# The router's statistics, transposes and gate products begun while the last messages arrive

### What is the reference?

```python
xn = _layernorm(x)
x = x + gnn(xn, src, dst, edge_weight) + mix(xn)   # gnn: support = xn @ weight; messages summed by row; + b
h = _layernorm(x)
gate_logits = h @ gate_w + gate_b                  # 256 x 16
topk_vals, topk_idx = jax.lax.top_k(gate_logits, 2)
topk_w = softmax(topk_vals)
x = x + _layernorm(h + sum(topk_w * expert(h, topk_idx))) * gamma + beta
```

### What does the change do?

Each tile's statistics begin in the last turns, when the last block that can touch it has been added. The tile pairs are transposed as they are, not normalised. The gate product is taken of the raw rows; the logits are set right afterwards with (raw - mean * column sums of the gate) * rstd + gate bias. The normalised rows are made by ScalarE, 16 tiles ahead of the softmax and 9 behind the copies of the counts. Top experts are chosen in two parts, of 16 and of 9 tiles. The biases are added one part per turn in turns 1 to 5 of the last chunk. Some tiles change place in SBUF.

```diff
+EARLY = 16
+RT_AT, RL_AT, STATS_LAG = 4, 6, 4
...
+        def settled(t):
+            return (NCH - 1) * ST + CC + t - 1
...
-            for h in range(2 * TL):
+            for h in range(2 * TL - 2):
                 half_act(h)
...
+            def x2T_copy(p_):
+                a, b = pair_tiles(p_)
                 after(act, "r_transposed", p_)
                 after(act, "r_logits_product", p_ - 2)
...
+            def xn2(t):
+                A(xu(t), xt(t), ACT.Identity, scale=rstd[:, t:t + 1], bias=nmr[:, t:t + 1]).then_inc(s["r_normed"], 1)
+            x2T_copy(0)
+            half_act(2 * TL - 2)
+            half_act(2 * TL - 1)
+            for p_ in range(1, NP):
+                x2T_copy(p_)
+            act.wait_ge(s["r_moments"], 1)
+            A(rstd[:, :], mv[:, :].rearrange("p (t k) -> p t k", k=2)[:, :, 1], ACT.Sqrt, bias=eps).then_inc(s["deviation"], 1)
+            act.wait_ge(s["r_scales"], 1)
+            for t in range(EARLY):
+                xn2(t)
...
+            def row_stats(t):
+                after(dve, "message_added", settled(t))
+                v.bn_stats(stats[:, 6 * t:6 * t + 6], xa[:, t * D:(t + 1) * D]).then_inc(s["r_stats"], 1)
...
+            def moments(n):
+                if n >= STATS_LAG:
+                    aggregate(n - STATS_LAG)
+                if n >= STATS_LAG - 1:
+                    row_stats(n - STATS_LAG + 1)
...
-                if i >= TL - 2:
-                    step += tuple((at, lambda j=j: biases(j)) for at, j in (((5, 0), (9, 1), (13, 2)) if i == TL - 2 else ((5, 3), (9, 4))))
+                if 1 <= i <= len(x_parts):
+                    step += ((5, lambda j=i - 1: biases(j)),)
+                step += tuple((k, lambda n=i * U + k: moments(n - CC)) for k in range(U) if i * U + k > CC + 1)
...
-            for t in range(TT):
-                v.bn_stats(stats[:, 6 * t:6 * t + 6], xa[:, t * D:(t + 1) * D])
...
+            done = ST - CC - STATS_LAG + 1
+            for t in range(done, TT):
+                row_stats(t)
+            for t in range(done - 1, TT):
+                last = aggregate(t)
+            last.then_inc(s["r_moments"], 1)
...
+            def top_experts(half):
+                a, b = ((0, EARLY), (EARLY, TT))[half]
...
+                TTo(rows_, (bkq, bvs)[half][:, 0:n * E].rearrange("p (n e) -> p n e", e=E), MC[:, a:b, :], ALU.subtract).then_inc(s["r_logits"], 1)
...
+            def RT(p_):
+                a, b = pair_tiles(p_)
+                after(pe, "message_added", settled(b - 1))
+                after(pe, "r_xT_copied", p_ - 2)
+                for k in range(2 * (b - a)):
+                    last = tr((btr, bsort)[p_ % 2][:, k * P:(k + 1) * P], xa[:, a * D + k * P:a * D + (k + 1) * P], ident)
+                last.then_inc(s["r_transposed"], 1)
...
+            def RL(p_):
...
+                for t in range(a, b):
+                    for k in range(2):
+                        last = mm(bank[:, (t - t0) * E:(t - t0 + 1) * E], x2T[:, p_ % 2, (2 * (t - a) + k) * P:(2 * (t - a) + k + 1) * P], gws[:, k, :], start=(k == 0), stop=(k == 1))
...
                     if half is not None:
                         half_pe(half + k // HU, k % HU)
+                        p_, odd = divmod(half * HU + k - CC - RT_AT, 2)
+                        if odd == 0 and 0 <= p_:
+                            RT(p_)
+                        if odd == 0 and 0 <= p_ - (RL_AT - RT_AT) // 2:
+                            RL(p_ - (RL_AT - RT_AT) // 2)
...
-            RT(0, 0)
-            RT(1, 1)
-            for p_ in range(TT // 2 + 1):
-                RL(p_, p_ % 2, min(2, TT - 2 * p_))
-                if 2 * p_ + 4 < TT:
-                    RT(p_ + 2, p_ % 2, min(2, TT - 2 * p_ - 4))
+            for p_ in range(NP):
+                if CC + 2 * p_ + RT_AT >= ST:
+                    RT(p_)
+                if p_ >= 1 and CC + 2 * (p_ - 1) + RL_AT >= ST:
+                    RL(p_ - 1)
+            RL(NP - 1)
```

More of the change, by code:

```diff
@@ L132, in gps_layer @@
         wAs = sb("wAs", [P, 2, 4 * D], f32, cm)
+        L = sb("L", [P, SORT, P], f32, cm)
+        O = sb("O", [P, 3, 5, P], f32, cm)
+        OV = sb("OV", [P, SORT, 2, P], f32, cm)
         wms = sb("wms", [P, 2, 2, D], f32, cm)
@@ L137, in gps_layer @@
         zeros = sb("zeros", [P, 264], f32, cm)
-        L = sb("L", [P, SORT, P], f32, cm)
-        O = sb("O", [P, 3, 5, P], f32, cm)
-        OV = sb("OV", [P, SORT, 2, P], f32, cm)
         rec = sb("rec", [P, 2, P], f32, cm)
@@ L156, in gps_layer @@
         cm.close()
+        x2T = sb("x2T", [P, 2, 2 * D], f32)
+        nmr = sb("nmr", [P, TT], f32)
+        LG = sb("LG", [P, TT * E], f32)
+        V8 = sb("V8", [P, TT, 8], f32)
+        I8 = sb("I8", [P, TT, 8], u32)
         b2s = sb("b2s", [P, E, D], f32)
         b1s = sb("b1s", [P, E * 4], f32)
-        x2T = sb("x2T", [P, 2, 2 * D], f32)
-        nmr = sb("nmr", [P, TT], f32)
         gw_ = sb("gw_", [P, 2, TT], f32)
@@ L175, in gps_layer @@
         cr = ExitStack()
-        LG = sb("LG", [P, TT * E], f32, cr)
-        V8 = sb("V8", [P, TT, 8], f32, cr)
-        I8 = sb("I8", [P, TT, 8], u32, cr)
+        MC = sb("MC", [P, TT, E], f32, cr)
         IF = sb("IF", [P, 2, TT], f32, cr)
@@ L218, in gps_layer @@
                   "sort_product": SORT, "message_product": U, "message_added": 8, "mix_y_read": 1,
-                  "mix_record_used": 1, "r_xT_copied": 2, "r_logits_product": 2, "r_logits": 2,
+                  "mix_record_used": 1, "r_xT_copied": 2, "r_logits_product": 2,
                   "token_transposed": 1, "token_xT_copied": 1, "hidden_product": 2, "hT_ready": 2, "expert_product": 4, "expert_result": 2}
@@ L228, in gps_layer @@
                  "mix_scales mix_shift mix_normed mix_transposed mix_x1T mix_h_product mix_gelu mix_y_product "
-                 "mix_stats2 mix_added r_stats r_normed r_transposed r_rows_stored r_counts "
+                 "mix_stats2 mix_added r_stats r_moments r_scales r_logits r_normed r_transposed r_rows_stored r_counts "
                  "r_counts_copied r_behind r_tile_experts r_tile_onehot r_experts_product r_onehot r_onehot_rows r_sorted "
@@ L364, in _ @@
             record(TT - 1)
-            sp.wait_ge(s["r_stats"], 1)
+            after(sp, "message_added", NCH * ST - 1)
             sp.dma_start(b1s[:, :], b1).then_inc(s["expert_params_in"], 16)
@@ L587, in _ @@
                 turn_act(turn + TL, turn - KV_TURN, turn - KV_TURN - 1)
-            for h in range(2 * TL):
+            for h in range(2 * TL - 2):
                 half_act(h)
-            act.wait_ge(s["r_stats"], 2)
-            A(rstd[:, :], mv[:, :].rearrange("p (t k) -> p t k", k=2)[:, :, 1], ACT.Sqrt, bias=eps).then_inc(s["deviation"], 1)
-            def x2T_copy(p_, h, n=2):
+            def x2T_copy(p_):
+                a, b = pair_tiles(p_)
                 after(act, "r_transposed", p_)
                 after(act, "r_logits_product", p_ - 2)
[L598 to L602, removed]
+                A(x2T[:, p_ % 2, 0:(b - a) * D], (btr, bsort)[p_ % 2][:, 0:(b - a) * D], ACT.Copy).then_inc(s["r_xT_copied"], 1)
+            def xn2(t):
[10 more added lines that the diff above has]
+                xn2(t)
             act.wait_ge(s["top2_softmax"], 1)
@@ L607, in _ @@
                 A(TM[:, 8 * q:8 * q + 8, 0:PT], B[1 + q][:, 0:8 * PT].rearrange("p (b t) -> p b t", t=PT), ACT.Copy).then_inc(s["r_counts_copied"], 1)
+            for t in range(EARLY, TT):
+                xn2(t)
             for q in range(PQ):
@@ L1033, in half_step, with aggregate @@
                 return tuple((n, f) for f in out)
+            def row_stats(t):
+                after(dve, "message_added", settled(t))
+                v.bn_stats(stats[:, 6 * t:6 * t + 6], xa[:, t * D:(t + 1) * D]).then_inc(s["r_stats"], 1)
+            def aggregate(t):
+                dve.wait_ge(s["r_stats"], t + 1)
+                return v.bn_aggr(mv[:, 2 * t:2 * t + 2], stats[:, 6 * t:6 * t + 6])
+            def moments(n):
[3 more added lines that the diff above has]
+                    row_stats(n - STATS_LAG + 1)
             last_at = TL - 1
@@ L1052, in _ @@
                 step = sum((half_step(2 * i + h, at, turn) for h in range(2) for at in range(HU)), ())
-                if i >= TL - 2:
-                    step += tuple((at, lambda j=j: biases(j)) for at, j in (((5, 0), (9, 1), (13, 2)) if i == TL - 2 else ((5, 3), (9, 4))))
+                if 1 <= i <= len(x_parts):
+                    step += ((5, lambda j=i - 1: biases(j)),)
+                step += tuple((k, lambda n=i * U + k: moments(n - CC)) for k in range(U) if i * U + k > CC + 1)
                 turn_dve(turn, i, 3 * P, None, None, None, "turn" if i < last_at else None, step=step)
-            dve.drain()
-            dve.sem_inc(s["r_stats"], 1)
-            for t in range(TT):
-                v.bn_stats(stats[:, 6 * t:6 * t + 6], xa[:, t * D:(t + 1) * D])
[L1062 to L1065, removed]
```

(56 more changed lines are left out.)

### What does the profiler show before the change?

How to read it: one execution, slowest core, us unless ns; L and a number is a source line. 1 busy time by engine, 2 the same in 40 slices (tenths; PEclk the granted TensorE clock), 3 DMA queues, 4 the chain that set the end, 5 groups by cost and what they waited for, 6 DMA issues and landing times.

```text
span 1221.3 us, 20627 instructions
## 1 busy us (share of the span) xinstructions
PE 979.3 (80%) x4862; PEld 780.8 (64%) x4862; DVE 882.6 (72%) x2691; ACT 544.4 (45%) x1521; POOL 716.2 (59%) x685
## 2 busy tenths in 40 slices
PE   1798899889898789888887878875747999999920
PEld 0487677667676566665664656543726999999910
DVE  7978489788599888887786877876473544555557
ACT  0776555445455556555564444410212333333322
POOL 0000577877777887777777777770004666665636
PEclk9998999999999899899998999975557999999965
DMA  6031333333534334534446655434206777776662
GB/s 211 18 121 65 95 101 111 94 101 108 112 109 118 103 98 114 108 112 145 126 150 109 198 181 182 139 93 111 86 1 177 210 210 216 208 211 207 198 233 99
DMA packets 101317, 164.58 MB, mean 135 GB/s; under 512 B 17251, under 2 KB 69581, under 8 KB 101122
## 3 DMA queue, kind: packets, MB, share of 16 engines
q0 software_dynamic: 30720, 83.99, 26.5%
q1 hardware_dynamic: 70530, 79.81, 19.9%
HBM read 139.03 MB, written 24.72 MB: 134 GB/s over the span
## 4 chain that ended last, share of the span: by engine, by line
PE 44%; DVE 17%; POOL 11%; issue 11%; DMA 10%; DVEq 3%; ACT 2%; SPq 0%; POOLq 0%
POOL g L415 11%; PE bank L1545 10%; PE bank L1553 9%; DMA g<-support,idxw 8%; PE bank L1356 7%; PE bank L1392 6%; DVE xa L916 2%; PE bank L1332 2%; DVE sel L847 2%; PE bank L1506 2%; PE bank L1326 2%; PE bank L1536 1%; DVE O L772 1%; PE bank L1528 1%; PE bank L1498 1%
## 5 line engine op out<-in xcount | busy, mean ns | idle before, releaser
L415 POOL DMA_INDIRECT g<-support,idxw x512 | 539.9, 1055 | 286.0 <-DVE idxw L844 146.1
L1392 PE MATMUL bank<-g,sel 128*128 128x256 f32 x1024 | 326.3, 413 | 93.8 <-DMA g<-support,idxw 82.4
L1392 PEld LDWEIGHTS bank<-g,sel 128*128 128x128 f32 x1024 | 183.8, 199 | 180.8 <-DMA g<-support,idxw 130.0
L1356 PE MATMUL bank<-OV,L 128*128 128x256 f32 x832 | 244.4, 395 | 20.6 <-ACT OV L502 17.2
L916 DVE TENSOR_TENSOR xa<-xa,bank 128x256 f32 x512 | 212.3, 415 | 60.0 <-PE bank L1392 46.9
L1356 PEld LDWEIGHTS bank<-OV,L 128*128 128x128 f32 x832 | 160.9, 197 | 52.6 <-ACT OV L502 26.3
L847 DVE TENSOR_SCALAR sel<-cs,win 128x128 f32<-128x128 f32 x512 | 175.3, 357 | 8.9 <-issue 8.2
L500 ACT ACTIVATE OV<-O,wt 128x128 f32<-128x128 f32 x421 | 161.7, 390 | 30.6 <-DVE O L772 30.5
L502 ACT ACTIVATE OV<-O,eid 128x128 f32<-128x128 f32 x389 | 151.2, 389 | 0.0
L623 ACT ACTIVATE hT<-bank,b1s 128x128 f32<-128x128 f32 x256 | 73.0, 368 | 148.1 <-PE bank L1545 148.1
L1545 PEld LDWEIGHTS bank<-x2T,w1c 128*128 128x128 f32 x1024 | 126.5, 195 | 3.2
(11 more groups left out here) (237 smaller groups left out, 1266.8 us busy)
## 6 DMA issues: line engine op xcount, KB each, us to landing
w2s<-in_w SPq DMA_DIRECT2D x64, 512.0 KB, 4.3
g<-support,idxw POOLq DMA_INDIRECT x512, 3.1
w1s<-in_w SPq DMA_DIRECT2D x16, 512.0 KB, 4.3
mr<-mixrec SPq DMA_DIRECT2D x25, 256.0 KB
w1s<-y_rows SPq DMA_DIRECT2D x4, 1024.0 KB, 9.9
mixrec<-qT SPq DMA_DIRECT2D x25, 128.0 KB, 1.9
xn<-u SPq DMA_DIRECT2D x5, 640.0 KB, 3.8
mixrec<-xr SPq DMA_DIRECT2D x12, 256.0 KB, 2.1
```

What stands on the lines that cost most here:

```text
L415: pool.indirect_dma_start(out=g[:, j, :], out_offset=None, in_=support[:, :], in_offset=bass.IndirectOffsetOnAxis(ap=idxw[:, j:j + 1], axi ...
L1356: mm(bsort[:, 0:2 * P], L[:, j, :], OV[:, j, :, :].rearrange("p a b -> p (a b)"), start=False, stop=False, skip_group_check=True).then_inc ...
L1392: mm(region(turn, k), sel[:, k, :], g[:, k, :], start=True, stop=True).then_inc(s["message_product"], 1)
```

### How long did it take before?

| What | us |
|---|---|
| Median of three runs | 1223.7 (1223.29 to 1226.03) |
| Profiled execution | 1223.21 |
| Its span | 1221.3 |
| TensorE busy in the span | 979.3 |
| VectorE busy in the span | 882.6 |
| GpSimd busy in the span | 716.2 |
| ScalarE busy in the span | 544.4 |

### Faster or slower?

The edit saved 2.8% of the run time.

The changed kernel took 1188.73 us (median of four runs, 1186.26 to 1191.08); in the same comparison the kernel before took 1223.49 us (1217.71 to 1226.03). The ratio is 0.9715, with a 95% interval of 0.9689 to 0.9741. The profiled execution took 1186.26 us, its span is 1184.0 us, 37.3 us shorter than the span before; it is the fastest of the four, so this is more than the 34.8 us between the medians.

What follows compares the result with a forecast made beforehand. One chain, last bucket addition through VectorE statistics, TensorE pairs and VectorE selection to the one-hot, 49.7 us, sets the end. Saving 34 us gives 1189, 22 us gives 1202; 27 us between them gives 1197 us, range 1187 to 1209.

Steps and rivals of the forecast that it cites:

- what stays behind the last message: From last bucket addition to one-hot: four statistics, five merges, three or four pairs, logit passes and maxima remain, about 15 us.
- the early statistics: On VectorE, 21 of 25 row statistics move ahead of the last message; no separate size given.
- the moved biases: Bias additions move into earlier turns, where VectorE has idle time; counted as nothing.
- The step that missed: the clock over the last messages: TensorE's clock over the last messages, held up in part by added busy time: gain between 22 and 34 us, 27 expected.
- the second case: Last message stays at 835 us, about 15 us remain behind it: 34 us saved, 1189 us.
- The way to slower: In TensorE's in-order queue, nine early pairs each wait some 4 us, 36 us plus 22 us of pairs: 1232; slower 0.03.
- the prediction's 22 us: Gain if TensorE's clock stays low: 8.3 + 11.7 us idle vanishes, some 2 us of maxima overlap; 1202 us.

### Why was the prediction right, and which step missed?

**The main cause.** The gain comes mostly from the router's thirteen tile pairs, each of them transposes followed by gate products on TensorE. Ten are now transposed, and nine multiplied, ahead of the last message's product, in a stretch whose end is set by the gathers of the messages. With the pairs put back behind the last message, and everything else as changed, the kernel was some 25 us slower (ratio to the kernel before 0.9921 against 0.9715), and the stretch from the last bucket addition to the one-hot of the chosen experts grew from 13.2 to 37.1 us. The moved work cost the last messages nothing: their last addition ended at 834.4 us, 0.5 us earlier than before, and from the issue of the 64th gather from the end to that addition it took 90.7 us before, 90.5 us with the change and 90.6 us with the pairs put back. The rest of the 36.7 us by which that stretch shrank, 12.8 us, is what the kernel with late pairs still has over the kernel before. Most of it answers to the 11.8 us of statistics and first normalised rows that stood ahead of the first pair: the rows are now transposed raw, and the logits set right afterwards. Beside it the late pairs end 25.6 us behind the last addition where they had taken 31.1 us, the first of them at a higher clock, and VectorE's work behind them took 4.6 us more. This split is read from the traces; no run put the normalisation alone back ahead of the transposes.

**Right: what stays behind the last message.** The prediction counted four statistics, five merges, the square root, a few pairs beside them, small passes and the maxima, and put them at about 15 us. The trace shows 13.2 us; the last pairs ended 2.9 us behind the last addition, beside VectorE's work.

**Right: the early statistics are worth having.** The prediction moved 21 of them off the tail. With all 25 back behind the last message, and the pairs early, that stretch grew by 8.2 us (8.17 us of statistics and 1.66 us of merges where 1.31 and 0.34 us had been), and the kernel by some 6.5 us, though by the times alone that is not clear of noise.

**Right: no cost of the moved biases can be seen.** With the five additions put back in the last two turns alone, the ratio was 0.9705 against 0.9715, within both intervals.

**The step that missed: the clock over the last messages.** The prediction had TensorE's clock between two cases, held in part, and so a gain of 27 us between 22 us (clock at 0.50, the moved pairs pushing the last messages back by 13 us) and 34 us (last message unmoved, 1189 us). The measured 1188.73 us is the second case whole, and nearly all of the 8 us by which the forecast of 1197 us is too slow is this step. That the median meets 1189 us so closely is partly luck: in the profiled executions the stretch behind the last addition shrank by 36.7 us, not 34, and the four times spread over 5 us. The granted clock was 1.00 in every window of 5 us from 800 to 835 us, where it had been 0.61 on the mean. A message product took 415 ns instead of 588, which by itself gave back 7.4 us of the 17.3 us that the early transposes and gate products took there, and 6.2 us of waiting were left over. Part of the higher clock is not the pairs' doing: they begin at 806.4 us, and from 800 to 805 us the clock was 1.00 already, while with the same early pairs and the biases back in the last two turns it was 0.69 there and 0.50 from 805 to 810 us.

That the pairs hold the clock over the last 10 us is shown from both sides, by one trace each: without them it fell to 0.60 and 0.50 in the last 10 us ahead of 835 us; with the same work done there for nothing, and the real pairs late, it was 1.00 in those 10 us. They are no guarantee: with the pairs early and the statistics late it was 0.52 from 820 to 825 us, and back at 1.00 from 830. That spell, some 7 us at the lower level by its windows, cost the last addition nothing: it came 90.3 us after the issue of the 64th gather from the end. Pricing moved work by its rows at the old place, 2.45 us a pair at 0.50, was the error; at 1.00 a pair took 1.28 us.

The Trainium skill says under "TensorE: Matmul & The Clock Gate", Part 1, that "the default state is throttled, and activity releases the throttle". The last 10 us of the messages agree: they ran at 1.00 with pairs between them and at 0.60 and 0.50 without. For one stretch the measurement differs, and it decides here: with the pairs put back behind the last message TensorE was busy 10.00 of 10 us from 850 to 860 us and stayed at 0.50.

**The way to slower did not occur.** The prediction feared that each early pair would make TensorE wait some 4 us for an addition or a copy. In the changed kernel from 800 to 835 us the transposes and the gate products have 0.0 us of idle time ahead of them; the four messages of distance between a tile's last block and its transposes were enough. With the biases back in the last two turns one such wait appears, of 0.8 us.

**What stays open.** No run held the clock at 0.50 over all of the early pairs, so what the move would be worth at that clock (the prediction's 22 us) was not measured. The run with the pairs done twice separates the two only roughly: with the clock at 1.00 when the late pairs begin, and about half of them done at it, the stretch was 31.1 us, 6.1 us less than with late pairs alone and 17.9 us more than with the pairs early.

### What carries over to other kernels?

A consumer of accumulated rows need not wait for the last message if the order of the messages bounds when each row can last be touched; find the engine's waits ahead of the join and put the consumer's work into them. Where a normalisation stands between, take the linear product of the raw rows and set it right with mean and deviation afterwards, so that TensorE does not wait for VectorE's statistics. Price work that moves into a stretch at the clock that the stretch will have with it, by rows at either level, and read from the profile whether the stretch's end is set by the engine that gets the work (here it was gathers).

### What did the runs show of the hardware that was not expected?

Adding 134 matrix instructions to 35 us raised TensorE's busy time from 25.5 to 29.0 us only, mostly because the granted clock went from 0.61 to 1.00.

The pairs did not hold the clock once the messages had ended. In the run that did them twice, the late pairs began at 1.00 and fell to 0.50 near 846.6 us without a pause in TensorE's work (5.00 of 5 us busy from 840 to 845 and from 845 to 850).

ScalarE takes longer than VectorE for the normalised rows, 588 ns each (25 of them, 12.5 us) against 409 ns, and here it costs nothing: the chain runs through VectorE, and from the start of the one-hot to the end of the span it is 336.3 us where it was 336.4 us.
